# Opening in halves, GpSimd's subtractions in another order, and w2's chunks laid where operands are freed

## The chip, the core and the metric

The kernel runs on one core of one Trainium2 chip. Its time is the device time of one execution in microseconds (us); the figure before is the median of three runs. The engines are PE (matrix products and transposes), DVE, ACT, POOL and SP (which issues most of the DMAs); each has its own instruction stream and waits on semaphores.

## The reference, cut to what matters

```python
w = attn_weight * (sum of |32x32 block of mask| > 0)      # 512 x 512, blocks kept or dropped
x = layernorm(x + x @ w.T)                                # 2048 tokens x 512
W = base + mean(|w - base|) * sign(w - base)              # for w1, w3 (1792 x 512) and w2 (512 x 1792)
h = silu(x @ W1.T) * (x @ W3.T)                           # 2048 x 1792
out = layernorm(x + h @ W2.T)
```

The block sum is of the mask itself, which holds zeros and ones. Everything is float32.

## The kernel before, in words

Every product is computed from operands split in a high and a low part, as three matmuls (high with high, high with low, low with high). Each engine's instructions stand in an order written out by hand; nothing is scheduled by a planner.

**Opening.** The mask and the attention weight arrive in four pieces of 128 rows, issued on SP one mask piece and one weight piece in turn, and then four tiles of x. DVE sums a mask piece (`sum_mask`), PE sums over blocks of rows (`sum_blocks`), DVE drops the blocks (`mask_weights`) and adds 1 on the diagonal (`add_identity`), so that the product gives x + x·wᵀ. PE turns each piece (`turn_weight`'s matmuls are those on `attn_weight`), ACT and DVE split it into high (`attn_weight_hi`) and low (`attn_weight_lo`). Then come 16 attention tiles, `attend(t)`, of 12 matmuls with 512 columns.

**Blocks.** The gate and up products are done in 28 blocks, numbered 0 to 27. From block 5 on, a block has 7 parts of 6 matmuls each (`PARTS`: two operands and a bank of PSUM), whose sums give four 512-column results. ACT copies the first part (`copy_p1`); DVE adds the others in five steps (U2, U3, C22, C21, C12: `add_part`); ACT applies silu in a gate block, DVE multiplies in an up block. A bank is free for a later part when these have read it. Beside that the operands of later blocks are prepared: POOL subtracts (`unit_difference`, L573, 128 x 1024 numbers), ACT takes signs, DVE builds rows (`build_rows`, L952) and adds operands together (`w_sums`, the last two steps of which are A_LO and A_REST). Even blocks have the `w_sums`, odd blocks the `build_rows`. In blocks 7 to 17 POOL also subtracts the 16 pieces of w2 from which its mean is formed (L597).

**The end of the blocks.** The 14 chunks of w2 are loaded a second time in groups of four; POOL subtracts (L604), ACT takes sign and scale (`w2_sign`, L769 and L772), POOL adds, PE turns the chunk, and ACT and DVE split it (`w2_part_hi`, L616, and `w2_part_lo`). The split chunks lie in the place that the operands of x's first half leave free after block 25, the last one to read them. h is stored to memory and read again in chunks, which ACT and DVE split (`h_hi`, `h_lo`).

**Down products.** For each of four groups of 512 tokens, 14 chunks times 4 tiles of 128 tokens times 3 matmuls. The banks of the first group's four tiles are those that block 27's last steps still read (`claim_out`: tile 2 waits for its C21, tile 3 for its C12).

## Time and profile before

| | us |
|---|---|
| median of three runs (521.63, 517.59, 521.21) | 521.21 |
| the profiled execution, its own time | 520.01 |
| span of the profiled execution | 518.2 |
| PE busy in it | 498.5 |

The profiled execution's time is 1.8 us more than its span and 1.2 us below the median. In the rows that follow further down, a timeline gives start and length of a run of like instructions, and behind them in brackets how long the engine had been idle and what released it. The table by stretch gives the stretch's start, end and length, the busy time of each engine with its number of instructions, PE's granted clock, the DMA engines' share and the rate moved.

### The profile page before, as it was taken

The page shows a single profiled execution, that of the slowest core. Times are in us where ns is not written, and L with a number is a line of the kernel's source. Part 1 is how long each engine was busy: PE and PEld are TensorE (multiplying, and loading weights), DVE is VectorE, ACT ScalarE, POOL GpSimd, SP SyncE. Part 2 cuts the span into 40 slices and gives each one's busy share as a digit, 9 for nine tenths or more (in the row PEclk, how much of TensorE's full clock was granted, in tenths as well). Part 3 has the DMA queues.
Part 4 walks back from the last instruction along what each step waited for, and adds up shares of the span by engine and source line. Part 5 has one row for each costly group of instructions (what it writes and reads, how often), then busy time and mean ns, then how long its engine had stood idle before and what let it go on. Part 6 is the DMA issues. An engine that isn't in the chain of part 4 may idle for free.

```text
span 518.2 us, 6441 instructions
## 1 busy us (share of the span) xinstructions
PE 498.5 (96%) x2228; PEld 407.6 (79%) x2228; DVE 370.3 (71%) x593; ACT 214.0 (41%) x362; POOL 142.6 (28%) x174
## 2 busy tenths in 40 slices
PE   3999999999999999999999999998999999999995
PEld 3788878788877888888788877776888888888884
DVE  5467893999889889889889878697786535344122
ACT  2269877664241452352352255736670240410000
POOL 1474373110123414422310243734301112112000
PEclk9999999999999999999999999999999999999998
DMA  8999958225543557556244917974993670920001
GB/s 276 296 350 302 393 201 211 81 98 160 158 134 113 176 146 236 154 164 215 71 127 150 215 44 142 239 166 88 316 348 112 192 266 20 314 112 27 35 20 42
DMA packets 88705, 89.57 MB, mean 173 GB/s; under 512 B 18528, under 2 KB 59488, under 8 KB 88672
## 3 DMA queue, kind: packets, MB, share of 16 engines
q1 hardware_dynamic: 88672, 89.15, 58.2%
q8 instruction: 18, 0.29, 0.2%
q14 instruction: 15, 0.12, 0.1%
HBM read 66.06 MB, written 23.07 MB: 172 GB/s over the span
## 4 chain that ended last, share of the span: by engine, by line
PE 73%; DVE 13%; DMA 4%; ACT 4%; issue 3%; SPq 1%; POOL 1%; DVEq 0%; POOLq 0%; ACTq 0%
PE attn L1355 52%; PE x_turned L1355 18%; DVE w_raw L952 2%; PE turned L1349 2%; DMA w_raw<-L_ffn_mean_w 2%; DVE h L1147 1%; DMA w_piece<-L_ffn_mean_w 1%; DMA attn_mask<-L_attn_mask 1%; SPq L462 1%; PE x_turned L1349 1%; ACT h L759 1%; DVE w_split L1161 1%; DVE sums L1112 1%; DVE w_ops_raw L988 1%; DVE sums L1128 1%
## 5 line engine op out<-in xcount | busy, mean ns | idle before, releaser
L1355 PE MATMUL attn<-x_ops,w_ops 128*128 128x512 f32 x810 | 195.3, 391 | 2.0 <-DVE sums L1116 0.8
L1355 PEld LDWEIGHTS attn<-x_ops,w_ops 128*128 128x128 f32 x810 | 151.1, 188 | 36.2 <-DVE sums L1116 2.8
L1355 PE MATMUL attn<-w_split,h_split 128*128 128x512 f32 x504 | 117.1, 389 | 0.4 <-DVE sums L1132 0.4
L1355 PEld LDWEIGHTS attn<-w_split,h_split 128*128 128x128 f32 x504 | 94.5, 188 | 20.5 <-DVE sums L1132 0.9
L1355 PE MATMUL x_turned<-x_ops,w_ops 128*128 128x512 f32 x336 | 85.7, 393 | 1.0 <-DVE h L1128 0.9
L1355 PEld LDWEIGHTS x_turned<-x_ops,w_ops 128*128 128x128 f32 x336 | 62.4, 188 | 16.5 <-DVE h L1128 3.0
L573 POOL TENSOR_TENSOR w_raw<-w_raw 128x1024 f32<-128x1024 f32 x12 | 29.8, 2481 | 143.8 <-DMA w_raw<-L_ffn_mean_w 143.8
L616 ACT ACTIVATE h_split<-h_split_raw 128x512 fp32r<-128x512 f32 x56 | 33.1, 626 | 60.6 <-DMA h_split_raw<-h_scratch 59.9
L616 ACT ACTIVATE sums<-attn 128x512 f32<-128x512 f32 x23 | 13.6, 590 | 75.2 <-PE attn L1355 75.2
L565 POOL TENSOR_TENSOR var_eps<-moments,epsilon 128x1 f32<-128x1 f32 x32 | 8.5, 267 | 123.9 <-DVE moments L931 123.9
L1355 PE MATMUL x_turned<-w_split,h_split 128*128 128x512 f32 x168 | 40.8, 390 | 1.0 <-DVE sums L1136 1.0
L1309 DVE TENSOR_TENSOR y<-residual,attn 128x512 f32<-128x512 f32 x12 | 8.3, 688 | 46.4 <-PE attn L1355 33.8
L1167 DVE TENSOR_TENSOR h_split<-h_split_raw,h_split 128x512 fp32r<-128x512 f32 x56 | 35.8, 695 | 6.5 <-ACT h_split L616 6.5
L1355 PE MATMUL attn<-attn_weight_split,x_split 128*128 128x512 f32 x144 | 37.9, 414 | 0.6 <-DVE x_split L924 0.6
L1355 PEld LDWEIGHTS x_turned<-w_split,h_split 128*128 128x128 f32 x168 | 31.5, 188 | 7.9 <-DVE sums L1136 1.5
L1355 PEld LDWEIGHTS attn<-attn_weight_split,x_split 128*128 128x128 f32 x144 | 27.5, 198 | 6.5 <-DVE x_split L924 1.0
L952 DVE SCALAR_TENSOR_TENSOR w_raw<-w_raw,scale 128x512 f32<-128x512 f32 x26 | 30.3, 1164 | 1.8 <-ACT w_raw L655 1.7
L759 ACT ACTIVATE h<-h 128x512 f32<-128x512 f32 x33 | 20.6, 627 | 26.2 <-DVE h L1128 19.7
L1147 DVE TENSOR_TENSOR h<-h,sums 128x512 f32<-128x512 f32 x36 | 28.7, 797 | 3.8
L604 POOL TENSOR_TENSOR w_raw<-w_raw 128x512 f32<-128x512 f32 x14 | 18.3, 1337 | 29.2 <-DMA w_raw<-L_ffn_mean_w 29.2
L616 ACT ACTIVATE w_ops<-w_ops_raw 128x1280 fp32r<-128x1280 f32 (+3 forms) x18 | 17.7, 991 | 18.6 <-DVE w_ops_raw L1066 16.7
L597 POOL TENSOR_TENSOR w_pieces<-w_pieces 128x448 f32<-128x448 f32 x16 | 22.4, 1407 | 8.2 <-DMA w_pieces<-L_ffn_mean_w 8.2
(142 smaller groups left out, 601.8 us busy)
## 6 DMA issues: line engine op xcount, KB each, us to landing
h_scratch<-h SPq DMA_DIRECT2D x56, 256.0 KB, 2.8
h_split_raw<-h_scratch SPq DMA_DIRECT2D x56, 256.0 KB, 6.4
w_raw<-L_ffn_w SPq DMA_DIRECT2D x64, 128.0 KB, 3.0
w_raw<-L_ffn_mean_w SPq DMA_DIRECT2D x64, 128.0 KB, 3.4
x<-L_attn_data SPq DMA_DIRECT2D x16, 256.0 KB, 8.1
x_scratch<-x_rows SPq DMA_DIRECT2D x16, 256.0 KB, 7.5
residual<-x_scratch SPq DMA_DIRECT2D x16, 256.0 KB, 7.4
out<-y SPq DMA_DIRECT2D x16, 256.0 KB, 2.0
```

Source lines behind the costliest of these rows:

```text
L565: pool.tensor_tensor(var_eps[:, one], moments[:, a, 1:2], epsilon[:], ALU.add).then_inc(root_step, 1)
L573: pool.tensor_tensor(part[:, DIFF], part[:, DIFF], part[:, BASE], ALU.subtract).then_inc(done, 1)
L597: pool.tensor_tensor(part[:, DIFF, :], part[:, DIFF, :], part[:, BASE, :], ALU.subtract).then_inc(w2p_diffed, 1)
L604: pool.tensor_tensor(part[:, DIFF], part[:, DIFF], part[:, BASE], ALU.subtract).then_inc(w2_diffed, 1)
L616: act.activation(dst, src, ACT.Copy).then_inc(done, 1)
L759: act.activation(h[:, to, :], src, ACT.Silu).then_inc(silu_done, 1)
L952: dve.scalar_tensor_tensor(out=diff, in0=diff, scalar=scale[:, m:m + 1], in1=base, op0=ALU.mult, op1=ALU.add).then_inc(w_built, 1)
L1147: dve.tensor_tensor(to, to, src, ALU.mult).then_inc(h_done, 1)
L1167: dve.tensor_tensor(h_split[b % 2][:, s, LO, :], h_raw[b % 2][:, s, LO, :], h_split[b % 2][:, s, HI, :].bitcast(FP32), ALU.subtract).then_ ...
L1309: dve.tensor_tensor(by_runs(y[:, t % 8, :]), natural(residual[:, t % 8, :]), by_runs(out_banks[a][:]), ALU.add).then_inc(added, 1)
L1349: last = pe.transpose(dst[:, n * P:(n + 1) * P], src, ident[:])
L1355: done = pe.matmul(dst, lhs(l), rhs(r), start=first and n == 0, stop=last and n == 2, skip_group_check=onto_read)
```

## The change

In the opening ACT issues the four weight pieces, ahead of anything else it does, and SP the mask, with x's first tile ahead of the last mask piece. POOL adds the identity. PE and DVE take masks, weights and x in another order, and `attend(0)` is computed in two halves of 256 columns, each of which waits for its own half of the weight.

On POOL `unit_difference` of an odd block now waits until DVE has ended the `w_sums` of the even block before it, the w2 pieces of an even block wait for its first step (A_S1), and the order of differences and pieces changes.

At the end, `w2_at` puts two chunks of w2 in the place of one operand, in the order in which block 25's parts read them for the last time, and `w2_part_hi` waits for that part alone. The work on w2 and h on ACT and DVE in blocks 22 to 27 is put in other places. In the first down group, tiles 0 and 1 are computed for three chunks ahead of tiles 2 and 3.

```diff
...
-SPLIT_AHEAD, H_AHEAD = 6, 3
+SPLIT_AHEAD, H_AHEAD = 8, 3
+
+W2_PLACES = [PARTS[n][1] for n in range(N_PARTS)]
+DOWN_FIRST = 3
...
+def w2_at(j):
+    return 2 * W2_PLACES[j // 2] + j % 2
...
-        mask_banks = xb[1:] + tp
+        mask_banks = (xb[1], xb[2], xb[1], xb[2])
...
             for a in range(KC):
                 rows = slice(a * P, (a + 1) * P)
                 sp.dma_start(amask[:, a, :], attn_mask[rows, :]).then_inc(mask_loaded[a], 16)
-                sp.dma_start(aw[:, a, :], attn_w[rows, :]).then_inc(aw_loaded[a], 16)
-            for t in range(TPG):
+                if a == 2:
+                    load_x(0)
+            for t in range(1, TPG):
                 load_x(t)
...
+                diagonal = aw[:, a, a * P:(a + 1) * P]
+                pool.wait_ge(aw_masked, a + 1)
+                pool.tensor_tensor(diagonal, diagonal, ident[:], ALU.add).then_inc(aw_ready, 1)
+
+            for a in range(KC):
+                add_identity(a)
...
-            for k in range(5, 20):
-                if k % 2 == 1:
-                    unit_difference((k + 5) // 2)
-                for c in w2_pieces_of(k):
-                    part = w2_piece[:, c % W2_RING]
-                    pool.wait_ge(w2p_loaded[c % W2_RING], 32 * (c // W2_RING + 1))
-                    pool.tensor_tensor(part[:, DIFF, :], part[:, DIFF, :], part[:, BASE, :], ALU.subtract).then_inc(w2p_diffed, 1)
-            unit_difference(UNITS - 1)
+            unit_difference(5)
+
+            def subtract_w2(c):
+                part = w2_piece[:, c % W2_RING]
+                pool.wait_ge(w2p_loaded[c % W2_RING], 32 * (c // W2_RING + 1))
+                pool.tensor_tensor(part[:, DIFF, :], part[:, DIFF, :], part[:, BASE, :], ALU.subtract).then_inc(w2p_diffed, 1)
+
+            for c in w2_pieces_of(W2_FROM):
+                subtract_w2(c)
+
+            for k in range(6, 21, 2):
+                made = MADE_IN[k]
+                if k > W2_FROM:
+                    if w2_pieces_of(k):
+                        pool.wait_ge(w_step, w_steps(made, A_S1))
+                    for c in w2_pieces_of(k):
+                        subtract_w2(c)
+                pool.wait_ge(w_step, w_steps(made, A_REST))
+                unit_difference((k + 6) // 2)
+                if k > W2_FROM:
+                    for c in w2_pieces_of(k + 1):
+                        subtract_w2(c)
             for g in range(0, IC, W2_GROUP):
...
+            for a in range(KC):
+
+                act.dma_start(aw[:, a, :], attn_w[a * P:(a + 1) * P, :]).then_inc(aw_loaded[a], 16)
...
             def w2_part_hi(j):
                 act.wait_ge(w2_turned, j + 1)
-                if j == 0:
-                    act.wait_ge(part_done, parts_before(last_block_of(UNITS - 1) - 1))
-                copy(w2_split[:, j, HI, :], w2_banks[j % 4][:], w2_hi)
+                act.wait_ge(part_done, parts_before(LAST_OF_PAIR) + j // 2 + 1)
+                copy(w2_split[:, w2_at(j), HI, :], w2_banks[j % 4][:], w2_hi)
...
                 if not plain(k) and k < BLOCKS - 1:
-                    if k == 26:
-                        w2_part_hi(0)
                     copy_p1(k)
...
                     if gate_or_up(k) == 0:
                         if k == 26:
-                            w2_part_hi(1)
+                            h_hi(0, 0)
+                            w2_part_hi(4)
+                            w2_part_hi(5)
                         silu(k, Q11)
+                        if k == 22:
+                            w2_sign(0)
                         if k == 26:
-                            w2_part_hi(2)
+                            w2_part_hi(6)
                         silu(k, Q22)
                         silu(k, Q21)
+                        if k == 26:
+                            h_hi(0, 1)
+                            h_hi(0, 2)
...
-                    if 22 <= k < 26:
-                        w2_sign(2 * (k - 22))
-                        w2_sign(2 * (k - 22) + 1)
+                    if k == 22:
+                        w2_sign(1)
+                    if k == 23:
+                        w2_sign(2)
+                        w2_sign(3)
                     if k == 25:
-                        for j in range(3):
-                            h_hi(0, j)
-                    if k == 26:
+                        w2_part_hi(0)
+                        w2_sign(4)
+                        w2_part_hi(1)
+                        w2_sign(5)
+                        w2_part_hi(2)
+                        w2_sign(6)
                         w2_part_hi(3)
+                        w2_sign(7)
                     if k == 27:
-                        w2_sign(8)
-                        w2_sign(9)
-                        w2_part_hi(4)
-                        w2_part_hi(5)
-                        w2_sign(10)
-                        w2_sign(11)
+                        w2_part_hi(7)
+                        for j in range(8, 12):
+                            w2_sign(j)
...
+            sum_mask(0)
+            sum_mask(1)
+            mask_weights(0)
+            mask_weights(1)
+            sum_mask(2)
+            sum_mask(3)
+            attn_weight_lo(0)
+            mask_weights(2)
+            attn_weight_lo(1)
+            mask_weights(3)
             attn_lo(0)
+            attn_weight_lo(2)
             attn_lo(1)
+            attn_weight_lo(3)
...
+                    if gate_or_up(k - 1) == 1 and k != 26:
                         multiply(k - 1, Q12)
+                    if k == 27:
+                        for j in range(3):
+                            h_lo(0, j)
...
+                add_part(k, SUM_U2)
+                if k == 25:
+                    w2_part_lo(0)
                 if k == 26:
-                    w2_part_lo(0)
                     turn_w2(4)
-                add_part(k, SUM_U2)
+                    turn_w2(5)
+                if k == 27:
+                    w2_part_lo(7)
...
-                if k == 27:
-                    w2_part_lo(3)
-                    turn_w2(7)
+                if k == 25:
+                    w2_part_lo(1)
                 if k == 26:
-                    w2_part_lo(1)
-                    turn_w2(5)
+                    w2_part_lo(4)
+                    w2_part_lo(5)
                 add_part(k, SUM_C22)
+                if k == 25:
+                    w2_part_lo(2)
                 if not gate:
                     multiply(k, Q22)
                 if k == 5:
                     t_part(1, T4_LO)
                 if k == 26:
-                    w2_part_lo(2)
                     turn_w2(6)
-                if k == 27:
-                    w2_part_lo(4)
+                    multiply(k - 1, Q12)
+                    w2_part_lo(6)
+                    turn_w2(7)
+                add_part(k, SUM_C21)
+                if k == BLOCKS - 1:
+                    add_part(k, SUM_C12)
                     turn_w2(8)
-                add_part(k, SUM_C21)
                 if not gate:
                     multiply(k, Q21)
                 if k == 24:
                     turn_w2(1)
                     turn_w2(2)
                 if k == 25:
-                    h_lo(0, 0)
-                    h_lo(0, 1)
-                    h_lo(0, 2)
-                if k == 27:
-                    w2_part_lo(5)
-            add_part(BLOCKS - 1, SUM_C12)
+                    w2_part_lo(3)
             multiply(BLOCKS - 1, Q12)
...
             def sum_blocks(a):
                 pe.wait_ge(mask_summed, a + 1)
+                if a >= 2:
+
+                    pe.wait_ge(aw_masked, a - 1)
                 pe.matmul(mask_banks[a][:, 0:NB], block_ones[:], mask_sums[:, a, :], start=True, stop=True).then_inc(blocks_summed, 1)
...
                 turn(aw_banks[a], [aw[:, a, c * P:(c + 1) * P] for c in range(KC)], aw_turned)
             def turn_x(t):
                 pe.wait_ge(x_loaded[t % TPG], 16 * (t // TPG + 1))
-                if t < 2:
-                    pe.wait_ge(aw_masked, t + 3)
-                else:
+                if t >= 2:
                     pe.wait_ge(x_lo, t - 1)
                 turn(tp[t % 2], [x[:, t % TPG, c * P:(c + 1) * P] for c in range(KC)], x_turned)
             def attend(t):
                 pe.wait_ge(x_lo, t + 1)
-                if t == 0:
-                    pe.wait_ge(aw_lo, KC)
                 if t >= 4:
                     pe.wait_ge(normed, t - 3)
-                for c in range(KC):
-                    done = product(x1_of_banks[t % 4][:], lambda l: xT[:, t % 2, l, c * P:(c + 1) * P],
-                                   lambda r: awT[:, r, c, :], c == 0, c == KC - 1)
+
+                for cols in (slice(0, HALF), slice(HALF, HID)) if t == 0 else (slice(0, HID),):
+                    if t == 0:
+                        pe.wait_ge(aw_lo, cols.stop // P)
+                    for c in range(KC):
+                        done = product(x1_of_banks[t % 4][:, cols], lambda l: xT[:, t % 2, l, c * P:(c + 1) * P],
+                                       lambda r: awT[:, r, c, cols], c == 0, c == KC - 1)
                 done.then_inc(attn_done, 1)
...
+            sum_blocks(0)
+            sum_blocks(1)
+            turn_weight(0)
+            turn_weight(1)
+            sum_blocks(2)
             turn_x(0)
+            sum_blocks(3)
+            turn_weight(2)
             turn_x(1)
+            turn_weight(3)
...
-            for j in range(FIRST_TURNS):
+            for tiles in ((0, 1), (2, 3)):
+                for j in range(DOWN_FIRST):
+                    if tiles[0] == 0:
+                        pe.wait_ge(hs_lo[0], j + 1)
+                        pe.wait_ge(w2_lo, j + 1)
+                    for a in tiles:
+                        if j == 0:
+                            claim_out(0, a)
+                        add_down(0, j, a)
+            for j in range(DOWN_FIRST, FIRST_TURNS):
                 pe.wait_ge(hs_lo[0], j + 1)
                 pe.wait_ge(w2_lo, j + 1)
                 for a in range(TPG):
-                    if j == 0:
-                        claim_out(0, a)
                     add_down(0, j, a)
...
```

PE in the opening: before, up to the first attention tile. `x1_turned`, `attn` and `turned` are PSUM banks, matmuls on `mask_sums` are `sum_blocks`, those on `ident` are transposes.

```order
L1360 MATMUL x1_turned_1<-mask_sums,block_ones 128x16
L1360 MATMUL x1_turned_2<-mask_sums,block_ones 128x16
L1349 MATMUL attn_0<-ident,attn_weight_65 128x128 x4
L1360 MATMUL turned_0<-mask_sums,block_ones 128x16
L1349 MATMUL attn_1<-ident,attn_weight_65 128x128 x4
L1360 MATMUL turned_1<-mask_sums,block_ones 128x16
L1349 MATMUL attn_2<-ident,attn_weight_65 128x128 x4
L1349 MATMUL x1_turned_0<-ident,attn_weight_65 128x128 x4
L1349 MATMUL turned_0<-ident,x_64 128x128 x4
L1349 MATMUL turned_1<-ident,x_64 128x128 x4
L1355 MATMUL attn_0<-attn_weight_split_62,x_split_63 128x512 x12
```

and now:

```order
L1412 MATMUL x1_turned_1<-mask_sums,block_ones 128x16
L1412 MATMUL x1_turned_2<-mask_sums,block_ones 128x16
L1398 MATMUL attn_0<-ident,attn_weight_65 128x128 x4
L1398 MATMUL attn_1<-ident,attn_weight_65 128x128 x4
L1412 MATMUL x1_turned_1<-mask_sums,block_ones 128x16
L1398 MATMUL turned_0<-ident,x_64 128x128 x4
L1412 MATMUL x1_turned_2<-mask_sums,block_ones 128x16
L1398 MATMUL attn_2<-ident,attn_weight_65 128x128 x4
L1398 MATMUL turned_1<-ident,x_64 128x128 x4
L1398 MATMUL x1_turned_0<-ident,attn_weight_65 128x128 x4
L1404 MATMUL attn_0<-attn_weight_split_62,x_split_63 128x256 x24
```

x's two tiles were turned behind all four weight pieces; now one is turned ahead of the third piece and one ahead of the fourth, and the tile's 12 matmuls are 24 of half the columns.

ACT at the border of blocks 24 and 25: before, from two silus of block 24 to block 25's copy of its first part (`sums<-attn`):

```order
L759 ACTIVATE h_56<-h_56 128x512 [waits summed] x2
L769 ACTIVATE w2_raw_1_73<-w2_raw_1_73 128x16x32 [waits w2_diffed]
L772 ACTIVATE w2_raw_1_73<-w2_raw_1_73,zero,scale 128x16x32 [waits w2_signed,scale_ready]
L769 ACTIVATE w2_raw_1_73<-w2_raw_1_73 128x16x32 [waits w2_diffed]
L772 ACTIVATE w2_raw_1_73<-w2_raw_1_73,zero,scale 128x16x32 [waits w2_signed,scale_ready]
L759 ACTIVATE h_56<-h_56 128x512 [waits summed]
L616 ACTIVATE sums_57<-attn_0 128x512 [waits h_done,part_done]
```

and now:

```order
L809 ACTIVATE h_56<-h_56 128x512 [waits summed] x3
L658 ACTIVATE sums_57<-attn_0 128x512 [waits h_done,part_done]
L658 ACTIVATE w2_split_74<-x1_turned_0 128x512 [waits part_done,w2_turned]
L819 ACTIVATE w2_raw_1_73<-w2_raw_1_73 128x16x32 [waits w2_diffed]
L822 ACTIVATE w2_raw_1_73<-w2_raw_1_73,zero,scale 128x16x32 [waits w2_signed,scale_ready]
L658 ACTIVATE w2_split_74<-x1_turned_1 128x512 [waits part_done,w2_turned]
```

Two chunks' sign and scale stood ahead of the last silu and the copy; now nothing does, and the first chunk of w2 is split, and the signs taken, behind the copy.

POOL around blocks 6 to 9: before (`w_raw` is `unit_difference`, `w2_pieces` a piece of w2):

```order
L573 TENSOR_TENSOR w_raw_55<-w_raw_55 128x1024 [waits raw_loaded_0]
L597 TENSOR_TENSOR w2_pieces_71<-w2_pieces_71 128x448 [waits w2p_loaded_0]
L597 TENSOR_TENSOR w2_pieces_71<-w2_pieces_71 128x448 [waits w2p_loaded_1]
L597 TENSOR_TENSOR w2_pieces_71<-w2_pieces_71 128x448 [waits w2p_loaded_2]
L573 TENSOR_TENSOR w_raw_55<-w_raw_55 128x1024 [waits raw_loaded_1]
```

and now:

```order
L624 TENSOR_TENSOR w2_pieces_71<-w2_pieces_71 128x448 [waits w2p_loaded_0]
L601 TENSOR_TENSOR w_raw_55<-w_raw_55 128x1024 [waits raw_loaded_0,w_step]
L624 TENSOR_TENSOR w2_pieces_71<-w2_pieces_71 128x448 [waits w2p_loaded_1,w_step]
L624 TENSOR_TENSOR w2_pieces_71<-w2_pieces_71 128x448 [waits w2p_loaded_2]
L601 TENSOR_TENSOR w_raw_55<-w_raw_55 128x1024 [waits raw_loaded_1,w_step]
```

The three pieces stood between the two differences; now one stands ahead of both, and the differences wait on `w_step`, which counts the `w_sums` that DVE has done.

## Rows read from the trace of the kernel before

**Rows 1.** The page's busy time and share of the span, by engine.

```profile
PE 498.5 (96%) x2228; PEld 407.6 (79%) x2228; DVE 370.3 (71%) x593; ACT 214.0 (41%) x362; POOL 142.6 (28%) x174
```

**Rows 2.** Busy time by stretch: block 7, and block 9.

```profile
152.29:162.71 10.42, 9.82 (x44) 7.80 (x42) 9.87 (x14) 1.83 (x3) 6.63 (x4) 1.00 0.08 28
172.23:181.75 9.52, 9.52 (x44) 7.88 (x42) 8.48 (x13) 3.89 (x10) 5.99 (x4) 1.00 0.53 172
```

**Rows 3.** Busy time by stretch: blocks 22, 23, 25, 26, 27, first three down chunks.

```profile
296.98:307.27 10.29, 9.95 (x44) 7.73 (x43) 9.09 (x13) 4.37 (x7) 5.68 (x4) 1.00 0.23 78
307.27:317.84 10.57, 9.98 (x43) 7.72 (x42) 7.55 (x14) 7.01 (x11) 5.14 (x4) 1.00 0.22 51
327.69:337.63 9.94, 9.81 (x43) 7.81 (x42) 6.17 (x9) 8.02 (x13) 9.05 (x8) 1.00 1.13 250
337.63:348.11 10.48, 10.14 (x44) 7.73 (x42) 10.06 (x17) 3.41 (x6) 4.64 (x4) 1.00 0.78 190
348.11:357.99 9.88, 9.81 (x43) 7.80 (x42) 6.37 (x10) 9.04 (x15) 4.71 (x5) 1.00 0.10 22
357.99:368.20 10.21, 8.74 (x37) 6.60 (x36) 8.45 (x14) 2.34 (x5) 3.67 (x3) 1.00 0.99 222
```

**Rows 4.** Timeline of the opening on DVE and PE, to the first attention tile.

```profile
7.74 0.69 DVE L888 TENSOR_REDUCE mask_sums<-attn_mask 128x16 f32<-128x512 int32 x1 [0.63 <-DMA attn_mask<-L_attn_mask]
8.34 0.28 DVE L901 TENSOR_TENSOR attn_weight<-attn_weight,ident 128x128 f32<-128x128 f32 x1
8.67 1.12 PE L1349 MATMUL attn<-ident,attn_weight 128*128 128x128 f32 x4 [1.50 <-DVE attn_weight L901]
9.14 0.68 DVE L888 TENSOR_REDUCE mask_sums<-attn_mask 128x16 f32<-128x512 int32 x1
11.08 0.68 DVE L906 TENSOR_TENSOR attn_weight_split<-attn,attn_weight_split 128x512 fp32r<-128x512 f32 x1
13.64 1.92 PE L1349 MATMUL turned<-ident,x 128*128 128x128 f32 x8
16.12 4.80 PE L1355 MATMUL attn<-attn_weight_split,x_split 128*128 128x512 f32 x12 [0.56 <-DVE x_split L924]
19.70 1.22 PE L1355 MATMUL attn<-attn_weight_split,x_split 128*128 128x512 f32 x4
```

**Rows 5.** Busy time by stretch: two microseconds of the opening.

```profile
6.00:8.00 2.00, 0.61 (x2) 0.50 (x2) 1.37 (x3) 0.00 (x0) 0.00 (x0) 1.00 1.05 342
```

**Rows 6.** Timeline of POOL and DVE in block 7, last row from block 17.

```profile
152.77 2.40 POOL L573 TENSOR_TENSOR w_raw<-w_raw 128x1024 f32<-128x1024 f32 x1 [16.79 <-DMA w_raw<-L_ffn_mean_w]
153.16 2.56 DVE L952 SCALAR_TENSOR_TENSOR w_raw<-w_raw,scale 128x512 f32<-128x512 f32 x1
155.13 4.27 POOL L597 TENSOR_TENSOR w_pieces<-w_pieces 128x448 f32<-128x448 f32 x3
157.02 1.37 DVE L952 SCALAR_TENSOR_TENSOR w_raw<-w_raw,scale 128x512 f32<-128x512 f32 x1
253.62 0.73 DVE L952 SCALAR_TENSOR_TENSOR w_raw<-w_raw,scale 128x512 f32<-128x512 f32 x1
```

**Rows 7.** Timeline of DVE, ACT, POOL and PE in blocks 22 to the down products.

```profile
299.10 1.51 DVE L1053 TENSOR_TENSOR w_ops_raw<-w_ops_raw 128x256 f32<-128x256 f32 x1
309.54 0.62 ACT L769 ACTIVATE w_raw<-w_raw 128x512 f32<-128x512 f32 x1
311.49 0.57 ACT L616 ACTIVATE sums<-attn 128x512 f32<-128x512 f32 x1
326.70 3.80 POOL L604 TENSOR_TENSOR w_raw<-w_raw 128x512 f32<-128x512 f32 x3 [10.40 <-DMA w_raw<-L_ffn_mean_w]
331.43 0.58 ACT L616 ACTIVATE sums<-attn 128x512 f32<-128x512 f32 x1
343.47 5.02 POOL L604 TENSOR_TENSOR w_raw<-w_raw 128x512 f32<-128x512 f32 x4 [6.73 <-DMA w_raw<-L_ffn_mean_w]
361.95 0.96 PE L1355 MATMUL x_turned<-w_split,h_split 128*128 128x512 f32 x3 [1.03 <-DVE sums L1136]
```

52 lines of the change are left out of this document (18 added, 34 removed).

## The prediction

> **What bounds the kernel now.** I read the page's busy times first: PE works in 96% of the span [rows 1], so only three things can move the time: the stretch before PE has work, places where PE stands between matmuls, and the rate of its matmuls. The table by stretch then gives each block's own time. A block without a stall, such as block 9, takes 9.52 us for its 42 matmuls, 0.227 each [rows 2]; that is the floor to measure others by. Against it block 7 loses 10.42 − 9.52 = 0.90 [rows 2], blocks 22, 23, 25, 26 and 27 lose 0.77, 1.05, 0.42, 0.96 and 0.36, and the first three down chunks (36 matmuls, 36 × 0.227 = 8.16) lose 10.21 − 8.16 = 2.05 [rows 3]. The timelines last: in the opening PE does nothing long before 8.67, and the first attention tile starts at 16.12 [rows 4]. These losses are all that the change can win; the attention tiles after the first, the blocks in between and the later down products keep their order.
>
> **The opening.** Removed from DVE: four additions of 0.28 [rows 4]; they go to POOL, where no row shows one of 128 x 128. It lies between DVE's 0.28 and a quarter-size-or-less share of POOL's 1.26 for 128 x 512 (5.02 for four) [rows 7]; I take 0.45, so an addition gets no cheaper, only parallel. What counts is the chain behind the last mask. Its sum ends at 9.14 + 0.68 = 9.82 [rows 4]; call that E. On DVE come weight 0's low part, mask 2, weight 1's low part, mask 3, each near 0.68 like the sum and the low part in [rows 4]: E + 2.74. POOL's addition makes it E + 3.2. PE meanwhile turns weight 2 (ready at E + 1.36 + 0.45, 1.12 long), four pieces of x (half of 1.92) and weight 3 (1.12) [rows 4]: E + 1.81 + 1.12 + 0.96 + 1.12 = E + 5.0, with waits E + 5.2 = 15.0 for `attend(0)`, against 16.12. The second half's weights follow while the first half runs, which takes over 2 us: covered. But E itself can move. Mask 2 was waited for until 7.74 [rows 4], so the opening is fed by DMA, at 342 GB/s with the DMA engines full [rows 5]. x's first tile and the last weight piece, 262 KB or 0.77 us each, can now land ahead of mask 3: E + 1.5, a start at 16.5. I take the middle, 15.75.
>
> The tile's own length hangs on PE's rate. Its first eight matmuls take (19.70 − 16.12) / 8 = 0.447 each, its last four 1.22 together [rows 4]; blocks run at 0.227 [rows 2]. That is the ratio of 1.2 to 2.4 GHz, though the granted clock reads 1.00 over the opening [rows 5]; before it PE had mostly stood. The halves have the same columns; I take 4.9, the odd 0.1 for twelve more instructions. End: 15.75 + 4.9 = 20.65 against 20.92, a gain of **0.3**. Ends: the full rate from the start (12 × 0.227 = 2.72, end 18.47) gains 2.4; start at 16.5 and the lower rate for all twelve (5.36, end 21.9) loses 1.0. The 0.3 is nearest to what the row itself shows, the change of rate late in the tile. SP issues four DMAs fewer; with the DMA engines full this only reorders what lands.
>
> **Blocks 7 to 17.** In block 7, POOL's difference starts at 152.77, released by its DMA after 16.79 of idle, and DVE's first row-building instruction beside it takes 2.56; the second, beside the three w2 pieces (4.27), takes 1.37, where block 17's, with POOL idle, takes 0.73 [rows 6]. The new wait on `w_step` lets the difference start no earlier, and since the DMA came last, no later either: the 2.56 stays. The three pieces go elsewhere, so 1.37 becomes 0.73. Gain **0.6** of block 7's 0.90; ends 0.2 (something else is late) and 0.9 (all of it). The other odd blocks have no such second collision to lose, and I count nothing there.
>
> The Trainium skill, page "SBUF — State Buffer", section "Who interferes with whom", says that DVE and GpSimd share one port pair as an exclusive lock, and that a DVE instruction with two SBUF inputs contends with a GpSimd instruction that reads SBUF. The 2.56 against 0.73 agrees; by that rule a difference put out of the building's way would win about 1.8 more in this block, and the releaser in the row, a DMA, is why I don't count that.
>
> **Blocks 22 to 27 and the first down chunks.** Block 23: the copy of its first part starts at 311.49, two sign-and-scale pairs and a silu behind the previous block; the sign at 309.54 and what follows up to the copy take 1.95, of which the pair is about 1.4 [rows 7]. One pair moved ahead brings the copy 1.4 forward, more than the 1.05 that the block loses; I leave 0.1 for whatever comes last then. Recovered: 0.95. Block 25: its copy waited until 331.43 behind signs that waited for POOL, whose difference DMA released at 326.70 [rows 7]; with nothing ahead of it the 0.42 goes. Block 26: 17 DVE instructions, 10.06 busy, more than the block's floor [rows 3]: DVE itself is the limit there. It loses three h low parts to block 27 and three w2 low parts to block 25, and gains three others and a turned chunk's work: 15 × 0.59 = 8.9, which fits, 0.96 recovered. Block 27: the copies and C12 come earlier, 0.36. Down: tile 2 waited 1.03 for C21 [rows 7]; six tile products, 18 × 0.227 = 4.1 us, now lie ahead of it, and the rest of the 2.05 was waiting for h and w2 parts, which now come before. Sum 0.95 + 0.42 + 0.96 + 0.36 + 2.05 = 4.74. Blocks 21, 22 (a 1.51 on DVE beside POOL [rows 7]) and 24 keep what they lose.
>
> Against it stands the same contention. Block 25 has POOL busy 9.05 of 9.94 and DVE's nine instructions at 0.69 each; block 26 has POOL at 4.64 and 0.59 [rows 3]. Nine times that 0.1 is 0.9, for two multiplies: 0.45 each. In the new order, as in the old, eight DVE instructions with both inputs in SBUF lie in blocks 25 to 27, but now two, one and five, the three h parts having gone to block 27, where the first down chunks wait for them. I charge one collision there, 0.45. **4.3** taken; ends 2.5 (the rival below) and 4.8.
>
> Queues passed: ACT's later signs, and so POOL's additions and the chunks from 8 on, come behind w2's first high parts, but chunk 8 is wanted only some 22 us after the down products begin (8 × 12 × 0.227). Copy 27 now stands behind three h parts; their loads were issued long before, and each takes ACT about 0.6, as a copy does [rows 7]; if that came last, it would cost block 27 its 0.36.
>
> **Sum.** 0.3 + 0.6 + 4.3 = 5.2 of the profiled 520.01: **514.8**. That execution was 1.2 under the median of 521.21, so against the median the forecast is 1.2% down. The measurement tells about 1% from no change: 516.0 and 526.4 are the borders.
>
> **Rivals.**
>
> *Full rate earlier* (0.12). With PE kept busy by turning x between the weights, the first tile runs at 0.227 from the start: opening 2.4 instead of 0.3, 512.7. For it, the transposes are packed more closely; against it, eight transposes without a pause ahead of the tile (13.64, 1.92) did not do it [rows 4].
>
> *DVE takes part of the late gain back* (0.27). The eight two-input instructions catch more than I charged: late gain 2.5, sum 3.4, **516.6**. For it, block 26's margin of 9.52 − 8.9 = 0.6 is one collision wide, and block 25, with four instructions more, comes to 13 × 0.69 = 9.0. Against it, DVE had 3.5 idle in block 27 [rows 3]. The 2.5 is 4.74 less five collisions of 0.45.
>
> *The second queue delays the masks* (0.11). Mask 3 lands 1.5 later and the tile loses 1.0: 520.01 + 1.0 − 4.9 = 516.1. For it, DMA was full [rows 5]. The Trainium skill, page "DMA: Bandwidth & Descriptors", sections "Queues, rings and completion order" and "Issuing engines are not separate DMA queues", says that each DMA engine takes turns between the queue rows it has work for, and that issuing from several engines saves only issue time. By that rule the weights on ACT's queue take half of each engine from masks and x, and this case is the one that comes.
>
> *Slower* (0.04): in blocks 25 to 27 each of the eight DVE instructions waits out a whole POOL instruction of 1.26 [rows 7], 10.1 in all. DVE's room is 0.5 in block 25, 0.6 in block 26 and, for eleven instructions of 0.6 in block 27, 2.9, of which I count half, the rest lying between steps that wait for PE: 2.6. So 7.5 reaches PE, more than the 5.2: 522.3. It passes the time before when seven of the eight are caught wholly (5.2 + 2.6 = 7.8 of 1.26 each). Against it, 0.45 each in block 25, where POOL hardly stood still [rows 3].
>
> **How the numbers follow.** Forecast 0.46, rivals 0.12, 0.27, 0.11, 0.04. The low end joins the best ends, 2.4 + 0.9 + 4.8 = 8.1: 511.9. The high end joins the second queue with the lower late gain, −1.0 + 0.6 + 2.5 = 2.1: 517.9. Outside lie the slower case and the tails of the others. Faster by over 1% holds nearly all of the forecast and the first rival, and a small part of the next two: 0.59. Slower by over 1% needs more than even the slower case gives: 0.02. The rest, 0.39, is within 1%.
>
> **What would show it.** The first tile starting between 15 and 16.5 and ending near 20.65; block 7's second building instruction at about 0.73 with the first still near 2.5; blocks 23, 25, 26 and 27 at 9.5 to 9.7; the first 36 down matmuls in about 8.2. The forecast is wrong if mask 3's sum ends past 11, if block 26 stays above 10, if copies in block 23, 25 or 27 again end late, or if new waits appear on w2's or h's low parts in the first down chunks.

## The result, and the profile after

The changed kernel takes 513.37 us (median of eight runs, 511.45 to 515.97), the kernel before 519.27 in its eight: a ratio of 0.9865, interval 0.984 to 0.989. On two other chips the same two kernels gave 0.9854 (0.982 to 0.988) and 0.9864 (0.983 to 0.990). The time lies in the stated range, 1.4 below the forecast of 514.8.

The profiled execution of the changed kernel took 511.45, the quickest of its eight, against 520.01 before: 8.6 apart, where the medians are 5.9 apart. So the differences of this one pair of profiles, which follow, sum to more than the change is worth.

The page's busy time by engine, to set beside [rows 1]:

```profile
PE 493.2 (97%) x2240; PEld 406.7 (80%) x2240; DVE 367.8 (72%) x589; ACT 214.7 (42%) x362; POOL 143.1 (28%) x178
```

Busy time by stretch after the change (start, end, length; PE, its weight loads, DVE, ACT and POOL with their counts; clock, DMA share, GB/s): blocks 7, 17, 22, 23, 25, 26, 27, and the first three down chunks.

```profile
150.04:159.80 9.76, 9.76 (x44) 7.81 (x42) 9.21 (x14) 1.83 (x3) 2.40 (x1) 1.00 0.08 31
245.48:255.00 9.52, 9.52 (x44) 7.88 (x42) 8.69 (x14) 3.90 (x10) 3.98 (x2) 1.00 0.09 33
293.33:303.53 10.20, 9.85 (x44) 7.73 (x43) 9.00 (x13) 5.71 (x9) 7.23 (x5) 1.00 0.21 76
303.53:313.05 9.52, 9.52 (x44) 7.88 (x43) 7.74 (x14) 5.68 (x9) 3.86 (x3) 1.00 0.32 72
322.89:332.41 9.52, 9.52 (x44) 7.88 (x43) 7.49 (x11) 8.04 (x14) 7.19 (x6) 1.00 1.12 255
332.41:341.93 9.52, 9.52 (x44) 7.88 (x43) 9.42 (x15) 4.27 (x8) 5.79 (x5) 1.00 0.74 167
341.93:351.47 9.54, 9.54 (x43) 7.87 (x42) 9.03 (x13) 7.58 (x14) 3.90 (x4) 1.00 0.86 185
351.47:359.63 8.16, 8.16 (x37) 6.76 (x36) 8.16 (x12) 4.64 (x9) 5.89 (x4) 1.00 0.63 205
```

Blocks 23, 25, 26 and 27 are at the floor of 9.52, and the down chunks at their 8.16; against [rows 3] that is 1.05 + 0.42 + 0.96 + 0.34 + 2.05 = 4.82, and with 0.09 from block 22 it is 4.9. Block 7 went from 10.42 [rows 2] to 9.76. From block 22's start to the fourth down chunk the pair gains 71.22 − 66.30 = 4.92.

The timeline of the opening after the change: the last mask's sum, three turns on PE (weight 2, x, weight 3), the first tile, and the second.

```profile
9.05 0.69 DVE L942 TENSOR_REDUCE mask_sums<-attn_mask 128x16 f32<-128x512 int32 x1 [0.85 <-DMA attn_mask<-L_attn_mask]
11.52 0.66 PE L1398 MATMUL attn<-ident,attn_weight 128*128 128x128 f32 x4 [0.73 <-POOL attn_weight L579]
12.02 0.60 PE L1398 MATMUL turned<-ident,x 128*128 128x128 f32 x4
12.72 0.66 PE L1398 MATMUL x_turned<-ident,attn_weight 128*128 128x128 f32 x4
13.13 3.35 PE L1404 MATMUL attn<-attn_weight_split,x_split 128*128 128x256 f32 x24
16.68 3.00 PE L1404 MATMUL attn<-attn_weight_split,x_split 128*128 128x512 f32 x12
```

The last mask is summed at 9.05, as before (9.14). But a turn of four pieces now takes 0.60 to 0.66 instead of 1.12 [rows 4], and 24 half matmuls 3.35: in this execution PE runs at its higher rate from 11.5 on, where it came to it at 19.7. Tile 1 starts 4.43 sooner than the 21.11 of before. What becomes of that, on DVE and PE between tiles 10 and 11 (tiles are numbered from 0):

```profile
50.02 1.23 DVE L971 TENSOR_TENSOR w_raw<-w_raw 128x1024 f32<-128x1024 f32 x1 [3.07 <-DMA w_raw<-L_ffn_mean_w]
53.34 0.36 PE L1453 MATMUL x_turned<-abs_sums,ones 128*128 128x7 f32 x2 [1.54 <-issue]
```

and the same subtraction in the kernel before:

```profile
51.37 1.22 DVE L936 TENSOR_TENSOR w_raw<-w_raw 128x1024 f32<-128x1024 f32 x1 [0.69 <-DMA w_raw<-L_ffn_mean_w]
```

DVE stands 3.07 us in front of the subtraction of w3's first piece, which starts 1.35 earlier than before, while tile 10 starts 3.74 earlier (48.35 against 52.09; the first 0.7 was lost at tiles 5 and 6). Behind it in DVE's queue are the tile's statistics and the low parts of x that PE needs next, so tile 11 starts 5.6 after tile 10 instead of 3.8. Block 5 starts at 130.19 against 132.44: of 4.43, 2.25 is left.

### The profile page after: what moved, and what is told of

It reads as the page before. It is cut to its first block, busy times and chain, and to the rows that moved or that the text cites. A ratio compares the mean times of both kernels' runs of the same rounds, so it can differ in the third digit from the quotient of the medians.

```text
span 509.7 us, 6492 instructions
## 1 busy us (share of the span) xinstructions
PE 493.2 (97%) x2240; PEld 406.7 (80%) x2240; DVE 367.8 (72%) x589; ACT 214.7 (42%) x362; POOL 143.1 (28%) x178
## 3 DMA queue, kind: packets, MB, share of 16 engines
q10 hardware_dynamic: 576, 1.05, 0.5%
## 4 chain that ended last, share of the span: by engine, by line
PE 86%; DVE 6%; SPq 4%; issue 2%; DMA 1%; ACT 0%; POOLq 0%; DVEq 0%; POOL 0%
PE attn L1404 61%; PE x_turned L1404 23%; SPq L394 3%; PE turned L1398 1%; DMA x<-L_attn_data 1%; DVE h L1194 1%; DVE w_raw L987 1%; SPq L382 1%; PE x_turned L1398 1%; SPq L400 0%; DVE stats L962 0%; DVE w_ops_raw L1088 0%; SPq L422 0%; DVE h L1175 0%; DVE x_ops L1031 0%
## 5 line engine op out<-in xcount | busy, mean ns | idle before, releaser
L1404 PE MATMUL attn<-attn_weight_split,x_split 128*128 128x512 f32 (+1 forms) x156 | 36.4, 382 | 0.0
L1194 DVE TENSOR_TENSOR h<-h,sums 128x512 f32<-128x512 f32 x36 | 29.8, 829 | 3.3
L624 POOL TENSOR_TENSOR w_pieces<-w_pieces 128x448 f32<-128x448 f32 x16 | 20.6, 1299 | 40.7 <-DVE w_ops_raw L1088 40.7
L987 DVE SCALAR_TENSOR_TENSOR w_raw<-w_raw,scale 128x512 f32<-128x512 f32 x26 | 28.9, 1112 | 2.1 <-ACT w_raw L701 2.0
L646 POOL TENSOR_TENSOR w_raw<-w_raw 128x512 f32<-128x512 f32 x14 | 20.1, 1465 | 20.9 <-DMA w_raw<-L_ffn_mean_w 20.9
```

The source lines that it names most:

```text
L624: pool.tensor_tensor(part[:, DIFF, :], part[:, DIFF, :], part[:, BASE, :], ALU.subtract).then_inc(w2p_diffed, 1)
L646: pool.tensor_tensor(part[:, DIFF], part[:, DIFF], part[:, BASE], ALU.subtract).then_inc(w2_diffed, 1)
L987: dve.scalar_tensor_tensor(out=diff, in0=diff, scalar=scale[:, m:m + 1], in1=base, op0=ALU.mult, op1=ALU.add).then_inc(w_built, 1)
L1194: dve.tensor_tensor(to, to, src, ALU.mult).then_inc(h_done, 1)
L1404: done = pe.matmul(dst, lhs(l), rhs(r), start=first and n == 0, stop=last and n == 2, skip_group_check=onto_read)
```

## The experiments

In the table, one profiled execution each: where the last mask's sum and tile 1 start, how far tile 11 starts behind tile 10, where block 5 starts; then the time against the kernel before on the same chip.

| kernel | last mask | tile 1 | tile 10 to 11 | block 5 | ratio (interval) |
|---|---|---|---|---|---|
| before | 9.14 | 21.11 | 3.8 | 132.44 | |
| changed | 9.05 | 16.68 | 5.6 | 130.19 | 0.9865 (0.984, 0.989) |
| opening alone | 8.94 | 16.58 | 5.6 | 132.04 | 0.9984 (0.996, 1.001) |
| POOL alone | 8.76 | 21.29 | 3.8 | 132.86 | 1.0002 (0.997, 1.003) |
| end alone | 9.46 | 21.78 | 4.9 | 135.28 | 0.9923 (0.990, 0.995) |
| changed, again | 9.07 | 17.72 | 5.5 | 130.80 | 0.9854 (0.982, 0.988) |
| weights on SP | 9.24 | 18.82 | 5.1 | 131.56 | 0.9864 (0.983, 0.990) |
| first tile whole | 10.25 | 21.60 | 5.8 | 134.86 | 0.9904 (0.987, 0.994) |
| subtraction later | 10.20 | 19.05 | 3.8 | 131.10 | 0.9836 (0.981, 0.987) |
| difference behind buildings | 9.78 | 18.38 | 4.9 | 132.59 | 0.9834 (0.981, 0.986) |
| 1 MB more | 9.59 | 18.46 | 4.8 | 135.51 | 0.9930 (0.990, 0.996) |
| three waits | 10.06 | 19.04 | 3.8 | 129.47 | 0.9801 (0.976, 0.984) |
| down as before | 9.01 | 17.67 | 5.7 | 131.29 | 0.9863 (0.982, 0.991) |
| changed, third time | 9.34 | 18.11 | 4.4 | 130.59 | 0.9864 (0.983, 0.990) |

### The three parts alone, and the whole again

```diff
 # opening alone: these parts of the change, the rest as before
+act.dma_start(aw[...])  +pool add_identity  +order of DVE, ACT and PE  +attend(0) in halves
 # POOL alone
+pool.wait_ge(w_step, ...)  +order of unit_difference and subtract_w2
 # end alone: all from block 22 on
+w2_at  +SPLIT_AHEAD 8  +order on ACT and DVE  +DOWN_FIRST
```

> The kernel before with the opening of the change alone. Theory (the first tile gains over 4 us because PE runs at its full rate by then, and the transfers of the attention stage take half of it back): first tile starts near 13.1, the second near 16.7, block 5 near 130.2, so 2.2 under before. Rival (as forecast: only the start moves, rate as before): gain 0.3. Second rival (transfers take all of it): first tile early, block 5 at 132 or later, gain 0.

> The kernel before with the new order and waits on POOL in blocks 5 to 20 alone. Theory (all second meetings of POOL and DVE in odd blocks go, in blocks 7, 14 and 17): block 7 loses 0.24 instead of 0.90, blocks 14 and 17 nothing instead of 0.23 and 0.48, gain 1.4. Rival (as forecast, block 7 alone): 0.6, block 17 still loses 0.48. Second rival (it was the earlier start of the attention stage that moved the transfers of blocks 14 and 17): blocks 14 and 17 lose as before, here where the opening is the old one.

> The kernel before with the changes from block 22 on alone (ACT, DVE, places of w2, order of the first down products). Theory: blocks 23, 25, 26, 27 lose under 0.05 each and the first 36 down matmuls take 8.16, gain 4.9; blocks 22 and 24 lose 0.7 and 0.3 as before. Forecast: 4.3. Rival (the late gain hangs on the earlier parts, as with transfers that come earlier): under 4.

> The whole change once more, for a second profile and more times. Theory (parts add up): 5 to 8 under before, first tile at 13.1, block 5 between 130 and 131.5, the same blocks without loss. Rival (the first profile was a lucky one): first tile later than 14 or more lost between tile 1 and block 5 than 2.2.

The opening alone brings its 4.5 at tile 1, and 0.4 by block 5, nearest to the second rival; in time 0.8 of 521.06, which may be nothing. Beside the stall ahead of tile 11 that execution lost 1.54 in blocks 0 to 4 on a low part of an operand, and 1.46 in block 11, below. POOL alone moves the time by nothing that can be measured; its blocks 7 and 14 lose 0.02 and 0.00, as the theory said, its block 17 does not (below). The end alone is worth 4.0 (2.6 to 5.5); from block 23 on its profile gains 60.93 − 56.14 = 4.79, as the theory said, but its block 22 lost 1.80 instead of 0.77. The whole again has its first tile at 14.01, nearly one later than expected, and block 5 at 130.80, within the expected. The parts sum to 0.9%, the whole is 1.4 to 1.5%; the intervals are too wide to say that they don't add up.

What a block loses in the middle hangs on when a transfer lands. Block 11 of the opening alone (its stretch, then POOL and DVE in it):

```profile
190.68:201.66 10.98, 9.82 (x44) 7.80 (x43) 10.14 (x14) 3.89 (x10) 6.25 (x4) 1.00 0.48 152
```
```profile
191.50 2.41 POOL L584 TENSOR_TENSOR w_raw<-w_raw 128x1024 f32<-128x1024 f32 x1 [11.46 <-DMA w_raw<-L_ffn_mean_w]
191.92 2.53 DVE L952 SCALAR_TENSOR_TENSOR w_raw<-w_raw,scale 128x512 f32<-128x512 f32 x1 [0.29 <-ACT w_raw L670]
193.86 1.61 POOL L608 TENSOR_TENSOR w_pieces<-w_pieces 128x448 f32<-128x448 f32 x1
195.76 1.59 DVE L952 SCALAR_TENSOR_TENSOR w_raw<-w_raw,scale 128x512 f32<-128x512 f32 x1
```

Here POOL's difference starts 0.83 into the block, and both buildings meet POOL. Block 17 after the change, and with POOL alone:

```profile
245.61 2.41 POOL L601 TENSOR_TENSOR w_raw<-w_raw 128x1024 f32<-128x1024 f32 x1 [5.21 <-DMA w_raw<-L_ffn_mean_w]
246.73 1.84 DVE L987 SCALAR_TENSOR_TENSOR w_raw<-w_raw,scale 128x512 f32<-128x512 f32 x1 [0.29 <-ACT w_raw L701]
```
```profile
249.30 2.41 POOL L573 TENSOR_TENSOR w_raw<-w_raw 128x1024 f32<-128x1024 f32 x1 [5.81 <-DMA w_raw<-L_ffn_mean_w]
249.82 2.44 DVE L966 SCALAR_TENSOR_TENSOR w_raw<-w_raw,scale 128x512 f32<-128x512 f32 x1 [0.29 <-ACT w_raw L669]
```

The difference starts 0.13 into the block and nothing is lost; with POOL alone it starts 0.73 into it and the block loses 0.54, and block 11 there 0.65. So the second rival held for block 17: POOL's new order did not mend it, the landing did. It did not hold for block 14, which loses nothing with POOL alone, nor with the opening alone. Block 7's second building is 0.74 with POOL alone, with the old opening: that part is POOL's.

### The second queue, the halves, the stall and the meeting, one at a time

```diff
 # weights on SP
-act.dma_start(aw[:, a, :], ...)
+sp.dma_start(aw[:, a, :], attn_w[rows, :]).then_inc(aw_loaded[a], 16)   # behind each mask piece
 # first tile whole
-for cols in (slice(0, HALF), slice(HALF, HID)) if t == 0 else (slice(0, HID),):
+for cols in (slice(0, HID),):
 # subtraction later
-DVE_AFTER_TILE = {..., 8: (W3, 0), 9: (W3, 1), ...}
+DVE_AFTER_TILE = {..., 9: (W3, 0), 11: (W3, 1), ...}
 # difference behind buildings
-pool.wait_ge(w_step, w_steps(made, A_REST))
+pool.wait_ge(w_built, 2 * nth((k + 4) // 2) + 2)
```

> The changed kernel, but SP issues the four weight pieces again, each behind its mask piece; the rest of the opening as changed. Theory (the second queue brings the first bytes in sooner, since two engines issue at once; in the changed kernel the first 10 us moved 307 GB/s against 276 before): under 285 GB/s in the first 10 us, last mask summed 0.5 to 1.5 later than 9.74, first tile near 14 to 15, block 5 one us later, total 0.5 to 1.5 above the changed kernel. Rival (the third rival of the forecast: the second queue takes turns with the masks and delays them): last mask summed earlier than 9.7, first tile no later than 13.1, total the same or lower.

> The changed kernel with the first attention tile in one piece of 12 matmuls of 512 columns, which waits for all four weights. Theory (transfers set the end of the attention stage): first tile starts near 14.9, tile 1 is 1.0 to 1.5 later than 16.7, but tile 12 and block 5 come within 0.4 of the changed kernel, total within 0.5 of it. Rival (the start is worth what it saves): block 5 and the total 1.0 to 1.5 later.

> The changed kernel with DVE's subtractions of w3's pieces 0 and 1, the first of which held DVE for 3.1 us on its transfer, one and two tiles later in DVE's order. Theory (the stall ahead of tile 11 is DVE's queue, not PE's own need of the data): tiles 10 and 11 lie 3.7 apart instead of 5.5, block 5 is 1 to 2 earlier, total 1 to 2 lower. Rival (the transfers are the bound whatever waits for them): the stall comes back at a later tile or in blocks 0 to 4, block 5 and the total within 0.5.

> The changed kernel with unit_difference of blocks 7 to 21 waiting until DVE has built both rows of its block, so that neither building instruction meets it. Theory (a block loses about what the difference's start lies behind 0.25 us into the block, since the first building then ends late): every first building instruction takes 0.73 to 0.8, no block from 7 to 20 loses anything, block 7's 0.2 goes, total 0 to 0.5 lower. Rival (a difference that starts 4 us later delays signs, and loads of the next unit): blocks 8 to 21 lose more than 0.3 in all, total not lower.

**Weights on SP.** The first 10 us move 275 GB/s instead of 307, the first tile starts at 14.19 and block 5 0.8 to 1.4 later than in the changed kernel, all as the theory said; tile 1 comes 0.7 to 2.1 later than in the three executions of the changed kernel; but the other kernels with the second queue have it between 16.6 and 19.05, so even that is not sure. The last mask's sum ends at 9.93, neither 0.5 to 1.5 later than 9.74 nor earlier, and the time is the same, 0.9864, as the rival said. What the second queue is worth in time is not shown.

**First tile whole.** The first tile starts only at 17.05:

```profile
17.05 4.36 PE L1404 MATMUL attn<-attn_weight_split,x_split 128*128 128x512 f32 x12 [1.51 <-DVE attn_weight_split L954]
```

It waits 1.51 for the last weight's low part, which the halves avoid; the last mask too was late, 10.25. Block 5 came at 134.86, not within 0.4 of the changed kernel, so the theory missed; nor is it the 1.0 to 1.5 of the rival. The transfers of this execution were slower: 273 GB/s from 10 to 20 us and 253 in the 20s, where the changed kernel moved 307 and 304. Two executions with the halves and a last mask as late (subtraction later, three waits) moved as little, 277 and 260, 272 and 271, so whether the late start slowed the transfers is not shown. In time the kernel is 0.4% above the changed one, and the intervals overlap; how much of that is the halves stays open.

**Subtraction later.** The stall ahead of tile 11 is gone (3.8) with no stall in its place. Block 5, at 131.10, is not earlier, since this execution's tile 1 is 0.9 to 2.4 later and PE waits for x before tile 10; from tile 1 to block 5 it takes 112.05, where the changed kernel takes 112.48 to 113.51. In time it is 0.2 to 0.3% below the changed kernel's three ratios, within the intervals. The edit did a second thing, which its theory does not name. DVE's building ahead of the last tile, in the changed kernel and here:

```profile
63.34 2.94 DVE L987 SCALAR_TENSOR_TENSOR w_raw<-w_raw,scale 128x512 f32<-128x512 f32 x1
```
```profile
66.22 0.74 DVE L987 SCALAR_TENSOR_TENSOR w_raw<-w_raw,scale 128x512 f32<-128x512 f32 x1
```

The 2.94 runs beside a subtraction of POOL (63.33, 2.40 long); here POOL's comes behind it, at 66.97. Tile 15 follows tile 14 after 2.86 instead of 4.10, which all other kernels of the table show but the three waits, the kernel before too. So about 1.2 of what the edit brings is this meeting, and 1.8 the stall.

**Difference behind buildings.** Block 17 of it:

```profile
248.88 0.75 DVE L987 SCALAR_TENSOR_TENSOR w_raw<-w_raw,scale 128x512 f32<-128x512 f32 x1 [0.29 <-ACT w_raw L701]
251.47 0.75 DVE L987 SCALAR_TENSOR_TENSOR w_raw<-w_raw,scale 128x512 f32<-128x512 f32 x1
252.30 2.40 POOL L601 TENSOR_TENSOR w_raw<-w_raw 128x1024 f32<-128x1024 f32 x1 [9.73 <-DVE w_raw L987]
```

Every building from block 7 to 21 takes 0.75, and no block from 7 to 20 loses anything. The later difference delays nothing. In time, 0.9834, it is again 0.2 to 0.3% below the changed kernel's ratios, within the intervals.

### The transfers, all three waits, and the order of the down products

```diff
 # 1 MB more: behind attn_weight_hi(3) on ACT
+for t in range(TPG):
+    act.dma_start(more_dram[t * P:(t + 1) * P, :], x_rows[t * P:(t + 1) * P, :]).then_inc(more, 16)
 # three waits: the last two edits above, and ahead of POOL's first subtraction of w2's chunks
+pool.wait_ge(w_step, w_steps(MADE_IN[22], A_S1))
 # down as before
-DOWN_FIRST = 3
+DOWN_FIRST = 1
```

> The changed kernel with 1 MB more to move: behind the last weight's high part, near 14 us, ACT issues four copies of 262 KB from x into a memory area that nobody reads. Theory (the attention stage ends when its transfers have landed, so what a stage saves in front of them is lost): at 340 to 390 GB/s the transfers behind it land 2.7 to 3.1 later, w3's piece 0 is subtracted near 53 instead of 50.1, block 5 and the total are 2 to 3 later. Rival (PE and DVE set the end, the transfers have room): piece 0 later, but block 5 and the total by less than 0.7.

> The changed kernel with three waits put elsewhere: w3's pieces 0 and 1 subtracted one and two tiles later, unit_difference behind the odd block's two buildings, and POOL's first subtraction of w2's second loading held until DVE has done the first w sum (A_S1) of block 22. Theory: no stall over 0.3 ahead of tile 11, no block from 7 to 20 loses anything, block 22's first w sum takes 0.42 instead of 1.51 and the block loses under 0.2 instead of 0.7; total 1.5 to 2.5 under the changed kernel. Rival (gains ahead of the transfers are lost again, only block 22 stays): 0.5 to 1.0 under it.

> The changed kernel with the first down products in the order of before: all four tiles of a chunk, then the next chunk. Theory (the order is worth the wait of tile 2 for C21, 1.03 before; the rest of the 2.05 went because w2's and h's low parts come earlier): the first 36 down matmuls take 8.16 plus 0.7 to 1.1. Rival (C21 and C12 come early enough in the new order of DVE, the order of tiles is worth nothing): 8.16 to 8.4. Second rival (the order is worth all of it): 10.0 to 10.2.

> The changed kernel once more, on the same chip as these, to compare them with. Both theories: 6 to 7.6 under the kernel before, blocks 22 and 24 lose 0.7 and 0.3, piece 0 of w3 subtracted near 50.1.

**1 MB more.** The subtraction of w3's first piece:

```profile
55.20 1.22 DVE L976 TENSOR_TENSOR w_raw<-w_raw 128x1024 f32<-128x1024 f32 x1 [2.30 <-DMA w_raw<-L_ffn_mean_w]
```

It comes 5 us later, block 5 some 5 later, and the time is 3.5 above the changed kernel on the same chip (517.20 and 513.66). PE itself waits for x there (waits of PE by what ended them: total, times, longest):

```profile
PE turned L1403 <- DMA x<-L_attn_data: 2.3, 3, 1.4
```

More than the 2 to 3 expected, and far from the rival's 0.7: as the work is ordered, the transfers set the end of the attention stage.

**Three waits.** 510.38 against 513.66 for the changed kernel on the same chip, 3.3 less where 1.5 to 2.5 was expected (five of its six runs lie below the other's quickest), and 2.0% under the kernel before. The two profiled executions are only 1.5 apart (510.53 and 512.07). Its tile 1 is 2.4 later than in the changed kernel's first profile, and its block 5 0.7 earlier. DVE at w3's first piece, then blocks 22 and 27, then DVE and POOL in block 22:

```profile
52.15 0.69 DVE L1032 TENSOR_TENSOR x_ops<-x_turned,x_ops 128x512 fp32r<-128x512 f32 x1 [0.36 <-ACT x_ops_raw L659]
52.76 1.22 DVE L972 TENSOR_TENSOR w_raw<-w_raw 128x1024 f32<-128x1024 f32 x1
```
```profile
292.36:301.89 9.53, 9.53 (x44) 7.84 (x42) 7.99 (x13) 5.30 (x8) 7.30 (x5) 1.00 0.22 81
340.29:350.51 10.22, 9.81 (x44) 7.81 (x42) 9.35 (x15) 7.52 (x14) 4.73 (x4) 1.00 0.79 183
```
```profile
294.09 0.42 DVE L1089 TENSOR_TENSOR w_ops_raw<-w_ops_raw 128x256 f32<-128x256 f32 x1
294.59 6.30 POOL L647 TENSOR_TENSOR w_raw<-w_raw 128x512 f32<-128x512 f32 x4 [4.99 <-DVE w_ops_raw L1089]
```

DVE takes the piece without a wait, the w sum of 1.51 [rows 7] takes 0.42, and block 22 is at the floor (0.93 lost in the changed kernel's third execution). Block 27 loses 0.70 here: on ACT and PE,

```profile
343.26 1.14 ACT L659 ACTIVATE h_split<-h_split_raw 128x512 fp32r<-128x512 f32 x2
344.31 0.58 ACT L659 ACTIVATE sums<-attn 128x512 f32<-128x512 f32 x1
344.94 1.65 PE L1405 MATMUL attn<-x_ops,w_ops 128*128 128x512 f32 x6 [0.41 <-ACT sums L659]
```

the copy of block 27's first part stands behind two high parts of h, which stand behind a late silu. The delay begins on DVE 1.23 before block 27. The change has put a multiply there, the last of block 25's results, ahead of block 26's C21, for which the silu waits; it runs beside POOL's subtractions of w2's chunks. In the changed kernel's first profile, and here:

```profile
340.69 1.08 DVE L1194 TENSOR_TENSOR h<-h,sums 128x512 f32<-128x512 f32 x1
```
```profile
339.06 1.83 DVE L1195 TENSOR_TENSOR h<-h,sums 128x512 f32<-128x512 f32 x1
```

In the eleven executions with the new end it takes 0.67 to 1.83. Block 27 loses 0.00 to 0.11 where it takes up to 1.23, 0.25 and 0.29 at 1.37, and 0.66 and 0.70 at 1.79 and 1.83.

**Down as before.** Block 27 and the first 36 down matmuls:

```profile
343.38:353.56 10.18, 9.81 (x44) 7.81 (x43) 9.30 (x15) 7.51 (x14) 4.69 (x4) 1.00 0.83 174
353.56:361.72 8.16, 8.16 (x38) 6.76 (x37) 7.96 (x10) 4.58 (x9) 6.02 (x5) 1.00 0.62 203
```

8.16 with the old order of tiles: the new order is worth nothing, and the first rival holds. The time, 513.68, says the same. The waits of before were two: 0.44 of tile 2 for C21, and the 1.03 of [rows 7] of tile 3, which writes `x_turned`, for C12:

```profile
359.95 0.96 PE L1355 MATMUL attn<-w_split,h_split 128*128 128x512 f32 x3 [0.44 <-DVE sums L1132]
```

C12 before, and with the down products as before:

```profile
361.21 0.68 DVE L1136 TENSOR_TENSOR sums<-sums,x_turned 128x512 f32<-128x512 f32 x1
```
```profile
353.75 0.69 DVE L1183 TENSOR_TENSOR sums<-sums,x_turned 128x512 f32<-128x512 f32 x1 [0.64 <-PE x_turned L1404]
```

It ended 3.9 behind the start of the down products and now ends 0.9 behind it, and DVE waits for PE there; tile 3 begins only at 355.60, 1.2 after C12's end.

## Why the prediction was right, and where not

**The bound and the end.** PE's stalls were the thing to count, and those after block 22 went as listed. The 4.3 measured 4.92 in the pair of profiles and 4.0 (2.6 to 5.5) in time for the end alone. The charge of 0.45 for a meeting with POOL was right in kind and put on the wrong instruction: the h parts in block 27 did not meet POOL there, the multiply that the change puts late in block 26 did, in some executions, and its delay went through the silu and the copy behind h parts, which the prediction had named among the queues passed with a price of 0.36. Block 27 lost 0.02 by this in the first profile and up to 0.70 in others. One reason was wrong: the 1.03 of the down products was tile 3's wait for C12, not tile 2's for C21, and both waits went because DVE has C21 and C12 ready sooner, not because six tile products stand ahead.

**The middle.** 0.6 for block 7 was right in the pair (0.66), though its loss with POOL's new order ranges from 0.00 to 0.67. That nothing else moves was wrong for the pair, where blocks 14, 15 and 17 lost 0.75 less. POOL's order is not what moved block 17: with it alone, block 17 still loses 0.54, and block 11, which lost nothing before, 0.65. There it lies in where the difference's transfer lands, a few tenths into the block or not. The Trainium skill ("SBUF — State Buffer", "Who interferes with whom") has DVE and GpSimd share a port pair as an exclusive lock; the trace agrees, with 0.75 against 2.53 for a building. But a difference moved out of the way won at most the 0.24 that block 7 still lost in the pair, not the 1.8 of one building: with a building of 2.52 the block lost no more than that.

**The opening.** This is the step that failed. Its 0.3 was put together from a start of the first tile at 15.75 and a tile of 4.9; the pair has 13.13 and 3.35, 4.17 less. Of that 0.83 is the last mask, which landed as before (9.05; up to 1.1 later in others), 1.79 the way from its sum to the tile, and 1.55 the tile. The way was too long for two reasons. The turns were added up by their lengths, 3.2 with 0.2 of waits, though each begins before the one ahead has ended: at the lower rate the three take 2.47 from start to start (11.54 to 14.01 in the changed kernel's second profile). And the slower rate of the rows before was carried over, where the first profile has 1.61 at the higher rate. That rate so early is the exception, as the last section shows. The first rival had the higher rate for the tile, at 0.12, but left its start at 15.75; that its 2.4 is near the 2.25 left at block 5 is chance. What no line of the prediction had is the second half: what was saved in front of the transfers is partly lost at the first instruction that waits for one. In time the opening alone is worth about 0.8, and with its interval perhaps nothing, so there the 0.3 is not refuted.

**The sum.** So 514.8 came near 513.37 in part by luck, with one term far too small against the profile and little of that term reaching the time. For the pair of profiled executions the sum, 5.2 against 8.6, was too small by the opening (1.95), the middle (0.8) and the end (0.6); 511.45 alone lies just under the range.

**The rivals.** DVE gave nothing back in blocks 25 and 26 with 11 and 15 instructions; what its meeting with POOL gave back came in block 27, up to 0.70. The slower case did not come. With the second queue the last mask's sum starts at 8.94 to 10.25 in ten executions, with one queue at 8.76 to 9.46 in four: later in some, but that the queue did it is not shown. Weights on SP gave the same time. The Trainium skill ("DMA: Bandwidth & Descriptors", "Issuing engines are not separate DMA queues") says that issuing from several engines saves issue time alone. The trace agrees: the second queue moved 307 GB/s against 275 in the first 10 us, but from 8 to 10 us both moved alike, 391 and 395.

## What to carry to other kernels

Follow a gain in an early stage to the first instruction behind it that waits for a transfer, and look at what is queued behind that instruction: here one subtraction, put a tile later, took away a stall of 1.8 that the earlier start had made. Where an engine's start hangs on a landing, what it collides with changes from one execution to the next; a wait on the end of the other engine's work (0.75 instead of up to 2.5 each time) takes the chance out of it, and here the later start cost nothing. Look also at what an edit moves past besides its target: the same subtraction, put later, took DVE's building out of a meeting with POOL. One pair of profiles can differ by half as much again as the medians, so read single terms from several executions.

## What the runs showed of the hardware

PE's rate in the opening differs between executions of one program. In the changed kernel's first profile the turn of weight 2 took 0.66, behind a pause of 0.73; in its second

```profile
11.54 1.11 PE L1398 MATMUL attn<-ident,attn_weight 128*128 128x128 f32 x4 [0.69 <-POOL attn_weight L579]
14.01 3.52 PE L1404 MATMUL attn<-attn_weight_split,x_split 128*128 128x256 f32 x24
```

it took 1.11 behind a like pause and the same work, and the higher rate came inside the first tile. So it was in nine of the eleven executions with the new opening, in eight of them between 14.7 and 17.2 us; only the changed kernel's first profile and that of the opening alone had it at the turn of weight 2. Tile 1 starts at 16.68 and 16.58 in these two and at 17.67 or later in the others. The profile's clock column reads 1.00 in all. The two rates, 0.447 and 0.227 for 512 columns [rows 2, 4], are as 1.2 to 2.4 GHz. What decides it was not tried.
